# Rebuilt routing stages, and expert weights loaded four rows to a partition, in a macaron layer with two expert stages

## The chip, the cores and the metric

One core of one Trainium2 chip runs the kernel. The metric is device microseconds of one launch; lower is better. The engines are TensorE (PE in the profile; PEld is its weight load), VectorE (DVE), ScalarE (ACT), GpSimd (POOL) and SyncE (SP), and 16 DMA engines that all queues share. A name with a q behind it, such as SPq, is an engine's instruction queue issuing a transfer.

## What is computed

Three sublayers on x of 4 x 512 tokens by 128 features, all f32:

```python
x = x + 0.5 * ffn(_layernorm(x), router_W, router_b, W1, b1, W2, b2)
x = x + attn(_layernorm(x), ...)      # itself: linear attention, then a lookup-GELU FFN of 512
x = x + 0.5 * ffn(_layernorm(x), router_W, router_b, W1, b1, W2, b2)
```

`ffn` is a mixture of 8 experts with one expert taken per token. The logits are x times `router_W` plus `router_b`; the expert is the one with the largest softmax probability and its gate is that probability; the expert computes relu(x W1[e] + b1[e]) W2[e] + b2[e] with 512 hidden features. In `attn` each of the 4 batches of 512 tokens is summed over its tokens without an order, so the order of tokens inside a batch is free.

## The kernel before

The 2048 tokens are 16 tiles of 128 rows, in four groups of four tiles, a group being a batch. In each expert stage the tokens are sorted by expert: tokens of one expert fill tiles of 128 rows, 23 tiles at most, and a tile has one expert. The program is written by engine, each with its own block and its own hand-written order; semaphores tie them together.

**First routing (m = 0).** SP loads x by group (L374), the router weights and bias (L375, L376), the first biases (L377), the second biases (L378), the first weights of all experts (L379, 2 MB) and the second weights of one expert at a time (L381, eight of 256 KB, as four blocks of 128 rows, so that a partition gets four pieces of 512 bytes). Then come four small vectors for the attention stage (L386). TensorE turns x (`turn_xn`, L858) and forms the mean of the router weights (L1022), VectorE subtracts it (L1473) and forms the statistics of each group (`begin0`), GpSimd the reciprocal root (`normaliser`, L497 to L512). TensorE forms logits (`logits`), and VectorE picks the expert of each token in two halves of eight tiles (`pick`, L1229 to L1245). The normalised rows are made by ScalarE for groups 0 and 1 (`renormalise`, L701) and by VectorE for groups 2 and 3 (L1218, behind each pick), and stored to `xn_scratch` in HBM by ScalarE's queue (L706).

`ranks` on TensorE counts the tokens of the same expert ahead of each token, `route` on VectorE turns that into a place (tile and row), and `tile_list` into a code for each of the 23 tiles, from which the expert follows. VectorE takes `hits` (L1272), makes the codes (L1296), `inq`, and 16 one-hot tables `inr` of the row wanted (`row_hits`, L1258, two ahead of the codes and 14 behind); `sources` on TensorE multiplies them into the token for each place (L968), and `list_sources` (L1264) turns that into offsets. GpSimd makes the experts' list from the codes (L554 to L556). Then GpSimd gathers the rows of a tile from `xn_scratch` (L549), and SP copies the tile's first weights and biases from `ew` into a slot of `ewc_own` (L390). SP, TensorE and ScalarE each load the lists into registers by `load_list`.

**Expert stage.** For each tile k: `turn` (a transpose, L978), a copy to `xT` by VectorE (L1349), `up` (four products of 128x128 with the first weights as the stationary operand, L985), relu by ScalarE (L681), `down` (four products added up, L1000), and the second bias by VectorE (L1355). TensorE's order is written out: turn(k + 2), up(k + 1), down(k). SP's loop goes up to eight tiles ahead; behind weights 8 to 13 it issues the attention weights (L409). Rows go back through `slot_scratch`.

**Second routing (m = 1)** runs group by group behind the attention sublayer. GpSimd scatters each token's row with its statistics and logits to `row_scratch` at its place (`scatter_rows`, L609) and forms the last reciprocal root (L501) behind two of the four scatters of the third group. VectorE forms the codes (L1339), a clamped list of codes (L1340) and from them by two steps the experts (L1341 to L1343). ScalarE's queue loads the rows of the first eight tiles (L332), SP the weights and the later rows. Results are scattered to the output (L617). `keep_warm(n)` is n products of 128x128 by 128x512 on constants that nothing reads (L842).

The stationary operand of `up` is a block of 128 adjacent columns:

```python
last = mm(up_bank(k, c)[:, c * P:(c + 1) * P], ewc[t.ahead][:, c * P:(c + 1) * P],
          xT[:, t.slot, :], start=True, stop=True)
```

## Time and profile before

| | |
|---|---|
| Median of 3 runs | 213.46 us (212.7 to 213.64) |
| The profiled execution's own time | 212.89 us |
| Its span, first to last instruction | 211.2 us |
| Mean granted clock of TensorE | 0.967 |
| Busy: TensorE, VectorE, GpSimd, ScalarE | 189.4, 124.2, 119.6, 107.2 us |
| DMA: moved, mean rate | 40.26 MB, 191 GB/s |

The profiled execution is one run with the hardware profiler on. A busy time is the sum over the whole span and says nothing on which stage waits for which; the chain of waits follows the work back from the last instruction, and the timeline lists the instructions of a stretch. Matmul times in the timeline are pipelined ones: eight passes that take 0.89 us in the chain overlap, and each is longer than its share. "Issue" is time in which an engine waited for nothing that the profile shows, such as loading registers. L numbers are lines of the kernel before.

### The profile page before, as it was taken

How to read it: one execution, taken by the hardware profiler on the slowest of the kernel's cores; microseconds unless marked ns; L12 is line 12 of the kernel's file. 1: busy time of each engine (PE TensorE's matmuls, PEld its weight loads, DVE VectorE, ACT ScalarE, POOL GpSimd, SP SyncE). 2: the span in 40 equal slices, each digit the busy share in tenths (PEclk: the TensorE clock that was granted, in tenths of full speed). 3: DMA queues.
4: the chain of work that ended last, by engine and by line, in shares of the span. 5: the costliest groups of instructions: out<-in, count | busy, mean ns of one | idle time of the engine just before them, and what ended most of it. 6: DMA issues, size and time to landing. Idle time of an engine off the chain costs nothing.

```text
span 211.2 us, 4550 instructions
## 1 busy us (share of the span) xinstructions
PE 189.4 (90%) x1414; PEld 158.3 (75%) x1414; DVE 124.2 (59%) x528; ACT 107.2 (51%) x316; POOL 119.6 (57%) x186
## 2 busy tenths in 40 slices
PE   5997839999999978988989999989699999999992
PEld 1763329999999866776865769679334999999991
DVE  4688911222224583988797584767421777777762
ACT  2630005556655679756978852510300676667670
POOL 7871377774667437644786540857770155455544
PEclk9998888999999999999999999999958999999999
DMA  5799688889775221599970000011119828775700
GB/s 171 213 390 345 183 286 313 280 259 350 253 263 165 74 76 40 234 414 416 417 287 1 2 3 0 27 41 44 41 54 320 307 99 284 261 262 173 251 25 0
DMA packets 29752, 40.26 MB, mean 191 GB/s; under 512 B 4229, under 2 KB 20392, under 8 KB 28704
## 3 DMA queue, kind: packets, MB, share of 16 engines
q1 hardware_dynamic: 23968, 33.58, 44.4%
q0 software_dynamic: 2496, 4.76, 8.2%
q10 hardware_dynamic: 3264, 1.62, 2.7%
q8 instruction: 12, 0.20, 0.4%
q14 instruction: 12, 0.10, 0.1%
HBM read 10.78 MB, written 14.46 MB: 120 GB/s over the span
## 4 chain that ended last, share of the span: by engine, by line
PE 66%; POOL 11%; DVE 8%; issue 7%; DMA 4%; ACT 2%; SPq 1%; DVEq 0%; POOLq 0%
PE bank L985 19%; PE bank L1000 17%; PE bank L1122 7%; PE bank L842 6%; PE bank L1138 5%; POOL xnT L570 4%; PE bank L978 3%; POOL h L579 2%; DMA Xg<-xn_scratch,srcu 2%; DMA rb<-in_L_ffn_router_b_dram 2%; POOL ew L627 1%; PE bank L889 1%; DVE xn L1218 1%; PE bank L1087 1%; POOL pay L501 1%
## 5 line engine op out<-in xcount | busy, mean ns | idle before, releaser
L681 ACT ACTIVATE hT<-bank,ewc_own 128x128 f32<-128x128 f32 x184 | 52.5, 368 | 61.4 <-PE bank L985 60.5
L985 PE MATMUL bank<-xT,ewc_own 128*128 128x128 f32 x368 | 49.9, 280 | 0.4 <-DVE xT L1349 0.4
L1000 PE MATMUL bank<-ew,hT 128*128 x368 | 48.9, 276 | 0.0
L985 PEld LDWEIGHTS bank<-xT,ewc_own 128*128 128x128 f32 x368 | 45.9, 196 | 0.9 <-issue 0.9
L1000 PEld LDWEIGHTS bank<-ew,hT 128*128 128x128 f32 x368 | 44.8, 192 | 0.5 <-issue 0.5
L617 POOL DMA_INDIRECT out_dram<-ysb,eqrq x23 | 22.5, 978 | 29.0 <-DVE ysb L1359 26.9
L842 PE MATMUL bank<-ones_bf 128*128 128x512 bf16 x83 | 26.9, 464 | 3.3 <-POOL ident L466 2.6
L549 POOL DMA_INDIRECT Xg<-xn_scratch,srcu x23 | 22.0, 956 | 13.7 <-PE bank L978 6.2
L1355 DVE TENSOR_TENSOR ysb<-bank,ewc_own 128x128 f32<-128x128 f32 x23 | 6.6, 289 | 28.1 <-PE bank L1000 26.7
L609 POOL DMA_INDIRECT row_scratch<-pay,posu x16 | 15.8, 986 | 10.9 <-DVE posu L1317 7.6
L570 POOL DMA_INDIRECT xnT<-slot_scratch,posu x16 | 15.3, 957 | 10.1 <-DMA slot_scratch<-ysb 6.5
L842 PEld LDWEIGHTS bank<-ones_bf 128*128 128x128 bf16 x83 | 8.6, 118 | 13.0 <-issue 7.2
L1349 DVE COPY xT<-bank 128x128 f32<-128x128 f32 x46 | 13.0, 282 | 9.1 <-PE bank L978 9.1
L978 PE MATMUL bank<-ident,Xg 128*128 128x128 f32 x46 | 13.0, 282 | 4.0 <-DMA Xg<-xn_scratch,srcu 3.3
L1138 PE MATMUL bank<-w,actT 128*128 128x128 f32 x128 | 16.3, 278 | 0.0
L1138 PEld LDWEIGHTS bank<-w,actT 128*128 128x128 f32 x128 | 15.1, 192 | 0.0
L1122 PE MATMUL bank<-h1T,w 128*128 128x512 f32 x32 | 14.4, 592 | 0.0
L1359 DVE SCALAR_TENSOR_TENSOR ysb<-bank,gate,ysb 128x128 f32<-128x128 f32 x23 | 8.1, 350 | 10.3 <-PE bank L1000 10.2
L776 ACT ACTIVATE actT<-ewc_own 128x512 f32<-128x512 int16 x16 | 9.3, 621 | 8.0 <-DVE ewc_own L1545 8.0
L978 PEld LDWEIGHTS bank<-ident,Xg 128*128 128x128 f32 x46 | 6.7, 146 | 5.0 <-issue 2.3
L1122 PEld LDWEIGHTS bank<-h1T,w 128*128 128x128 f32 x32 | 5.8, 190 | 5.7 <-issue 5.5
L1545 DVE TENSOR_SCALAR ewc_own<-bank 128x512 int16<-128x512 f32 x16 | 10.0, 682 | 0.1
(226 smaller groups left out, 294.9 us busy)
## 6 DMA issues: line engine op xcount, KB each, us to landing
ewc_own<-ew SPq DMA_DIRECT2D x46, 322.0 KB, 3.1
row_scratch<-xn SPq DMA_DIRECT2D x8, 1024.0 KB, 10.6
ew<-in_L_ffn_W_dram SPq DMA_DIRECT2D x1, 2048.0 KB, 11.2
ew<-in_L_ffn_W_dram SPq DMA_DIRECT2D x8, 256.0 KB, 8.2
slot_scratch<-ysb SPq DMA_DIRECT2D x23, 64.0 KB
eqrq<-row_scratch SPq DMA_DIRECT2D x15, 70.0 KB, 2.4
x<-in_L_attn_x_dram SPq DMA_DIRECT2D x4, 256.0 KB, 3.7
xn_scratch<-xn ACTq DMA_DIRECT2D x4, 256.0 KB, 6.8
```

The source lines that it names most:

```text
L549: g.indirect_dma_start(out=Xg[:, k % UNROLL, :], out_offset=None, in_=xn_scr, in_offset=bass.IndirectOffsetOnAxis(ap=srcu[:, k:k + 1], axis=0)
L570: g.indirect_dma_start(out=Yg[:, t, :], out_offset=None, in_=here, in_offset=bass.IndirectOffsetOnAxis(ap=posu[:, t:t + 1], axis=0)).then_ ...
L609: g.indirect_dma_start(out=row_scr, out_offset=bass.IndirectOffsetOnAxis(ap=posu1[:, t:t + 1], axis=0), in_=pay[:, t, :], in_offset=None). ...
L617: g.indirect_dma_start(out=out_rows, in_=ysb[:, k, :], in_offset=None, bounds_check=TOK - 1, oob_is_err=False, out_offset=bass.IndirectOff ...
L681: last = A(hT[:, t.slot, c * P:(c + 1) * P], up_bank(k, c)[:, c * P:(c + 1) * P], ACT.Relu, scale=0.5 if m else 1.0, bias=ewc[t.ahead][:, ...
L842: mm(bank[2][:, :], ones_bf[:, :], bc(ones_bf[:, :].unsqueeze(1), [P, 4, P]), start=True, stop=True)
L978: nc.tensor.transpose(bank[t.parity][:, 0:P], Xg[:, t.ahead, :], ident[:, :]).then_inc(xg_T, 1)
L985: last = mm(up_bank(k, c)[:, c * P:(c + 1) * P], ewc[t.ahead][:, c * P:(c + 1) * P], xT[:, t.slot, :], start=True, stop=True)
L1000: last = mm(bank[4 + t.parity][:, 0:D], hT[:, t.slot, c * P:(c + 1) * P], ew[:, bass.ds(e[k], 1), W2_AT + c * D:W2_AT + (c + 1) * D].squee ...
L1122: mm(hidden_bank(c)[:, :], w1[:, c * P:(c + 1) * P], h1T[:, b % 2, :], start=True, stop=True).then_inc(u_ps, 1)
L1138: last = mm(row_bank(b, j)[:, j * P:(j + 1) * P], actT[:, b % 2, c, j * P:(j + 1) * P], w2[:, c, :], start=c == 0, stop=c == FC - 1)
L1349: v.tensor_copy(xT[:, t.slot, :], bank[t.parity][:, 0:P]).then_inc(xT_ready, 1)
```

## The change

Places and orders change; the arithmetic of the layer doesn't.

- A partition now holds four adjacent tokens of a group (2 KB of x in one piece) instead of one token of each tile; the tables of token numbers follow.
- The second weights are loaded four adjacent rows to a partition (one piece of 2 KB); chunk c of the hidden features is then every fourth feature, so `up` reads its stationary columns four apart, and the first biases are transposed the same way. Three of the eight loads are issued by ScalarE's queue, and the wait for all of them stands at the first `down`.
- First routing: router weights are loaded by ScalarE's queue, the shift for the normalisation is formed by VectorE, normalised rows by ScalarE (groups 0, 1, 3) and GpSimd (group 2); four one-hot tables are made by ScalarE in two operations each and two by GpSimd; one addition moves into a matmul; VectorE makes the experts' list by a shift of whole codes, and SP takes its experts from the codes in registers. TensorE loads its list ahead of `sources`.
- Counts of `keep_warm` change; `up(0)` goes ahead of `turn(1)` in the first expert stage as in the second.
- Second routing: one scatter instead of two ahead of the last reciprocal root; the experts' list in two steps; rows of the first five tiles by ScalarE's queue, of the next three by SP behind the weights of tile 2; SP waits until TensorE has loaded its list.
- The four small vectors of the attention stage go behind weights 14 to 17 in SP's loop.

```diff
--- before.py
+++ after.py
-BY_ACT = 2
+ROWS_BY_ACT = 4
+ROWS_BY_POOL = 2
+POOL_ROWS = 2
+W2_BY_ACT = 3
...
-    x_v = x_d.rearrange("b (t p) d -> p (b t) d", p=P)
+    x_v = x_d.rearrange("b (p j) d -> p b j d", j=GT)
     xn_scr = nc.dram_tensor("xn_scratch", [TOK, D], f32, kind="Internal").ap()
 
-    xn_scr_v = xn_scr.rearrange("(t p) d -> p t d", p=P)
+    xn_scr_v = xn_scr.rearrange("(b p j) d -> p b j d", b=NG, j=GT)
...
+        def expert_of(code):
+
+            return within(within(code - (code >> (TPE_BITS + 3)), NE * TPE - 1) >> TPE_BITS, NE - 1)
...
+        def load_w2(eng, experts):
+
+            for e in experts:
+                eng.dma_start(ew[:, e, W2_AT:EW].rearrange("p (c d) -> p c d", d=D),
+                              ew2_d[e, :, :].rearrange("(p c) d -> p c d", c=FC)).then_inc(w2_in, 16)
...
-                sp.dma_start(x[:, g * GT:(g + 1) * GT, :], x_v[:, g * GT:(g + 1) * GT, :]).then_inc(x_in[g], 16)
-            sp.dma_start(rw[:, :], rw_d).then_inc(rw_in, 16)
-            sp.dma_start(rb[:, :], rb_d.unsqueeze(0).broadcast_to([P, NE])).then_inc(rw_in, 16)
-            sp.dma_start(eb1r[:, :], eb1_d.rearrange("e (c p) -> (e c) p", p=P)).then_inc(eb_in, 16)
+                sp.dma_start(x[:, g * GT:(g + 1) * GT, :], x_v[:, g, :, :]).then_inc(x_in[g], 16)
+            sp.dma_start(rb[:, :], rb_d.unsqueeze(0).broadcast_to([P, NE])).then_inc(rb_in, 16)
+            sp.dma_start(eb1r, eb1_d).then_inc(eb_in, 16)
             sp.dma_start(ew[:, :, B2_AT:W2_AT], eb2_d.unsqueeze(0).broadcast_to([P, NE, D])).then_inc(ew_in, 16)
             sp.dma_start(ew[:, :, W1_AT:W1_AT + F], ew1_d.rearrange("e p f -> p e f")).then_inc(ew_in, 16)
-            for e in range(NE):
-                sp.dma_start(ew[:, e, W2_AT:EW].rearrange("p (c d) -> p c d", d=D),
-                             ew2_d[e, :, :].rearrange("(c p) d -> p c d", p=P)).then_inc(w2_in, 16)
+            load_w2(sp, range(NE - W2_BY_ACT))
             attention_weights = [(wq[:, :], wq_d), (wkv[:, 0:D], wk_d), (wkv[:, D:2 * D], wv_d), (wo[:, :], wo_d),
                              (w1[:, :], w1_d), (w2[:, :, :], w2_d.rearrange("(c p) d -> p c d", p=P))]
-            for j, v in enumerate((g1_d, b1_d, g2_d, b2_d)):
-                sp.dma_start(gb[:, j:j + 1], v.rearrange("(d a) -> d a", a=1)).then_inc(w_in, 16)
+            attention_weights += [(gb[:, j:j + 1], v.rearrange("(d a) -> d a", a=1))
+                                  for j, v in enumerate((g1_d, b1_d, g2_d, b2_d))]
...
-            sp.wait_ge(eid_ready, 1)
-            experts = load_list(sp, eid[0:1, 0:NT], NE - 1)
+            sp.wait_ge(whole_ready, 1)
+            codes = load_list(sp, codei[0:1, 0:NT], NE * TPE - 1)
...
-                load_weights(t, experts[k])
+                load_weights(t, expert_of(codes[k]))
...
-            sp.wait_ge(list_ready, 1)
-            experts = load_list(sp, lists[0:1, 0, :], NE - 1)
+            sp.wait_ge(codes_ready, 1)
+            codes = load_list(sp, lists[0:1, 0:NT], CODES - 1)
             sp.wait_ge(b2_halved, 1)
+            sp.wait_ge(experts_loaded, 1)
             for k in range(NT):
                 t = Tile(k)
-                if k == UNROLL:
-                    sp.wait_ge(codes_ready, 1)
-                    codes = load_list(sp, lists[0:1, 1, :], CODES - 1)
+                if k == FIRST:
                     for g in range(NG):
                         sp.wait_ge(scattered[g], 16 * GT)
+                    for n in range(SURE, UNROLL):
+                        load_rows(sp, Tile(n), codes[n])
...
+            def first_rstd(n):
+
+                ts = slice(n * GT, (n + 1) * GT)
+                pool.wait_ge(stats_ready, n + 1)
+                link(g.tensor_scalar(vin[:, n % 2, :, 0:1], mv[:, ts, 1:2], 1.0, EPS, ALU.mult, ALU.add))
+                g.tensor_tensor(out=rstd[:, ts, 0:1], in0=vin[:, n % 2, :, 0:1], in1=mhalf[:, :, 0:1], op=ALU.pow
+                                ).then_inc(rstd_ready, 1)
...
+            end_selectors()
             pool.wait_ge(const_ready, 2)
-            for at in range(NG):
-                normaliser(at)
-
+            for n in range(NG):
+                first_rstd(n)
+            step_selectors()
...
+            for t in range(POOL_ROWS * GT, (POOL_ROWS + 1) * GT):
+                last = g.tensor_scalar(xn[:, t, :], x[:, t, :], mv[:, t, 0:1], rstd[:, t, 0:1], ALU.subtract, ALU.mult)
+            last.then_inc(xn_by_pool, 1)
+
+            pool.wait_ge(rf_ready, 1)
+            for t in range(T - ROWS_BY_ACT - ROWS_BY_POOL, T - ROWS_BY_ACT):
+                g.tensor_scalar(inr[:, t, :], rowid[:, :], rf[:, t:t + 1], token1[:, t:t + 1], ALU.is_equal, ALU.mult
+                                ).then_inc(inr_by_pool, 1)
...
-                pool.wait_ge(code_ready, 1)
-                link(g.tensor_scalar(eidf[:, :], code[:, :], 1.0 / TPE, 0.5 / TPE - 0.5, ALU.mult, ALU.add))
-                link(g.tensor_scalar(eidf[:, :], eidf[:, :], MAGIC, MAGIC, ALU.add, ALU.subtract))
-                g.tensor_scalar(eid[:, :], eidf[:, :], NE - 1.0, None, ALU.min).then_inc(eid_ready, 1)
-                pool.wait_ge(xn_stored, 16 * NG)
+                for b in range(NG):
+                    pool.wait_ge(xn_stored[b], 16)
...
-                scatter_rows(b - 1, range(GT // 2))
+                ahead_of = GT // 2 if b + 1 < B else 1
+                scatter_rows(b - 1, range(ahead_of))
                 normaliser(LN_AT["m1", b] - 1)
-                scatter_rows(b - 1, range(GT // 2, GT))
+                scatter_rows(b - 1, range(ahead_of, GT))
...
+            def row_hits():
+
+                act.wait_ge(const_ready, 12)
+                act.wait_ge(rf_ready, 1)
+                for n, t in enumerate(range(T - ROWS_BY_ACT, T)):
+                    last = A(off_row[:, n, :], rowid[:, :], ACT.Abs, scale=-1.0, bias=rf[:, t:t + 1])
+                last.then_inc(off_ready, 1)
+                act.wait_ge(off_ready, 1)
+                for n, t in enumerate(range(T - ROWS_BY_ACT, T)):
+                    A(inr[:, t, :], off_row[:, n, :], ACT.Relu, scale=minus_token1[:, t:t + 1], bias=token1[:, t:t + 1]
+                      ).then_inc(inr_by_act, 1)
+
+            act.dma_start(rw[:, :], rw_d).then_inc(rw_in, 16)
             nc.scalar.preload_act_table_set("natural_log_exp_and_others")
-            take_xn(0, 0)
-            take_xn(0, 1)
+            for g in range(NG):
+                take_xn(0, g)
             renormalise(0)
-            take_xn(0, 2)
-            take_xn(0, 3)
             renormalise(1)
-            for g in range(BY_ACT):
-                store_xn(g)
+            store_xn(0)
+            store_xn(1)
+            renormalise(3)
+            store_xn(3)
+            store_xn(POOL_ROWS)
             exponentials()
-            for g in range(BY_ACT, NG):
-                store_xn(g)
+            row_hits()
+            load_w2(act, range(NE - W2_BY_ACT, NE))
             experts(0)
...
-            codes = load_list(act, lists[0:1, 1, 0:UNROLL], CODES - 1)
+            codes = load_list(act, lists[0:1, 0:SURE], CODES - 1)
             for g in range(NG - 1):
                 act.wait_ge(scattered[g], 16 * GT)
             for k in range(SURE):
                 load_rows(act, Tile(k), codes[k])
-            act.wait_ge(scattered[NG - 1], 16 * GT)
-            for k in range(SURE, UNROLL):
-                load_rows(act, Tile(k), codes[k])
...
-            keep_warm(WARM_START // 2)
+            keep_warm(5)
...
-                mm(R[:, NE:T * NE], ones_bf[:, :], spread(0), start=True, stop=False, skip_group_check=True)
+                mm(R[:, 0:T * NE], ones_bf[0:1, :], bc(ecapb[0:1, 0, :].unsqueeze(1), [1, T, NE]),
+                   start=True, stop=False, skip_group_check=True)
+                mm(R[:, NE:T * NE], ones_bf[:, :], spread(0), start=False, stop=False, skip_group_check=True)
...
-                        last = mm(up_bank(k, c)[:, c * P:(c + 1) * P], ewc[t.ahead][:, c * P:(c + 1) * P],
+                        last = mm(up_bank(k, c)[:, c * P:(c + 1) * P],
+                                  ewc[t.ahead][:, 0:F].rearrange("d (p c) -> d c p", c=FC)[:, c, :],
                                   xT[:, t.slot, :], start=True, stop=True)
...
+                    if m == 0 and k == 0:
+                        pe.wait_ge(w2_in, 16 * NE)
...
                 turn(0)
-                if m == 1:
-                    keep_warm(3)
-                    up(0)
-                    turn(1)
-                else:
-                    turn(1)
-                    up(0)
+                keep_warm(2 if m else 1)
+                up(0)
+                turn(1)
...
             turn_xn(0, 0)
+            pe.wait_ge(rw_in, 16)
+            mm(bank[4][:, 0:NE], avg[:, :], rw[:, :], start=True, stop=True).then_inc(rwmean_ps, 1)
             turn_xn(0, 1)
-            pe.wait_ge(rw_in, 32)
-            mm(bank[4][:, 0:NE], avg[:, :], rw[:, :], start=True, stop=True).then_inc(rwmean_ps, 1)
             for g in range(NG):
-                keep_warm(2)
                 if g + 2 < NG:
                     turn_xn(0, g + 2)
+                if g < 2:
+                    keep_warm(1)
                 logits(0, g)
-            pe.wait_ge(eb_in, 16)
-            nc.tensor.transpose(bank[7][:, 0:NE * FC], eb1r[:, :], ident[0:NE * FC, 0:NE * FC]).then_inc(eb1_T, 1)
-            keep_warm(8)
+                if g == 1:
+                    pe.wait_ge(eb_in, 16)
+                    for c in range(FC):
+                        last = nc.tensor.transpose(bank[7][:, c * NE:(c + 1) * NE],
+                                                   eb1r.rearrange("e (p c) -> e c p", c=FC)[:, c, :], ident[0:NE, 0:NE])
+                    last.then_inc(eb1_T, 1)
+            keep_warm(4)
             ranks()
+            tile_list()
             keep_warm(2)
-            tile_list()
-            keep_warm(WARM_ROUTE // 2)
-            sources()
-            keep_warm(WARM_GATHER // 2)
             pe.wait_ge(eid_ready, 1)
             e = load_list(pe, eid[0:1, 0:NT], NE - 1)
-            keep_warm(2)
-            pe.wait_ge(w2_in, 16 * NE)
+            sources()
+            keep_warm(10)
             experts(0, e)
...
-            keep_warm(WARM_ROUTE // 2)
+            keep_warm(4)
             pe.wait_ge(list_ready, 1)
-            e = load_list(pe, lists[0:1, 0, :], NE - 1)
-            keep_warm(12)
+            e = load_list(pe, lists[0:1, NT:2 * NT], NE - 1)
+            mm(bank[2][:, 0:P], ones_bf[:, :], ones_bf[:, :], start=True, stop=True).then_inc(experts_loaded, 1)
+            keep_warm(8)
             experts(1, e)
...
+            def first_shift(g):
+
+                ts = slice(g * GT, (g + 1) * GT)
+                dve.wait_ge(rstd_ready, g + 1)
+                v.scalar_tensor_tensor(out=shift[:, ts, 0:1], in0=rstd[:, ts, 0:1], scalar=-1.0, in1=mv[:, ts, 0:1],
+                                       op0=ALU.mult, op1=ALU.mult).then_inc(shift_ready, 1)
...
-                                     in1=bc(ecap[:, :].unsqueeze(1), [P, T, NE]), op=ALU.add))
-                v3_done = later(v.tensor_tensor(out=v3[:, :, :], in0=v3[:, :, :], in1=oh[:, :, :], op=ALU.mult))
-                dve.wait_ge(dve_chain, v3_done)
+                                     in1=oh[:, :, :], op=ALU.mult))
...
+                v.tensor_scalar(codei[:, :], code[:, :], NE * TPE - 1.0, None, ALU.min).then_inc(whole_ready, 1)
                 v.tensor_tensor(out=inq[:, :, :], in0=bc(code[:, :].unsqueeze(1), [P, T, NT]),
                                 in1=bc(qf[:, :].unsqueeze(2), [P, T, NT]), op=ALU.is_equal).then_inc(inq_ready, 1)
-                row_hits(range(2, T))
+                dve.wait_ge(whole_ready, 1)
+                v.tensor_scalar(eid[:, :], codei[:, :], TPE_BITS, None, ALU.arith_shift_right).then_inc(eid_ready, 1)
+                row_hits(range(2, T - ROWS_BY_ACT - ROWS_BY_POOL))
...
-                v.tensor_scalar(lists[:, 1, :], code[:, :], CODES - 1.0, None, ALU.min).then_inc(codes_ready, 1)
-                link(v.tensor_scalar(eidf[:, :], code[:, :], 1.0 / TPE, 0.5 / TPE - 0.5, ALU.mult, ALU.add))
-                link(v.tensor_scalar(eidf[:, :], eidf[:, :], MAGIC, MAGIC, ALU.add, ALU.subtract))
-                v.tensor_scalar(lists[:, 0, :], eidf[:, :], NE - 1.0, None, ALU.min).then_inc(list_ready, 1)
+                link(v.tensor_scalar(codei[:, :], code[:, :], NE * TPE - 1.0, None, ALU.min))
+                v.tensor_scalar(lists[:, NT:2 * NT], codei[:, :], TPE_BITS, None, ALU.arith_shift_right).then_inc(list_ready, 1)
+                v.tensor_scalar(lists[:, 0:NT], code[:, :], CODES - 1.0, None, ALU.min).then_inc(codes_ready, 1)
...
             pick(0, 0, 2)
-            renormalise(2)
+            first_shift(2)
+            dve.wait_ge(eb1_T, 1)
+            v.tensor_copy(ew[:, :, B1_AT:B2_AT], bank[7][:, 0:NE * FC].rearrange("p (c e) -> p e c", c=FC)
+                          ).then_inc(ebias_ready, 1)
             pick(0, 2, 2)
-            renormalise(3)
-            dve.wait_ge(eb1_T, 1)
-            v.tensor_copy(ew[:, :, B1_AT:B2_AT], bank[7][:, 0:NE * FC].rearrange("p (e c) -> p e c", c=FC)
-                          ).then_inc(ebias_ready, 1)
+            first_shift(3)
             route()
```

## Rows read from the trace of the kernel before

**Rows 1.** The page's busy us, share of the span and instructions.

```profile
PE 189.4 (90%) x1414; PEld 158.3 (75%) x1414; DVE 124.2 (59%) x528; ACT 107.2 (51%) x316; POOL 119.6 (57%) x186
```

**Rows 2.** Chain of waits, whole span: start us, length us, what.

```profile
15.73 0.33 DVE xn L1218 x2
...
24.39 0.85 issue
...
26.80 3.68 DMA Xg<-xn_scratch,srcu
...
30.99 1.71 PE bank L985 x8
...
36.19 0.89 PE bank L1000 x8
...
38.09 0.89 PE bank L1000 x8
...
89.74 2.26 POOL h L579 x4
```

**Rows 3.** Timeline, 0 to 26 us: start, length, engine, line, idle before.

```profile
6.00 1.04 POOL L507 TENSOR_TENSOR rstd<-vin,mhalf 128x4 f32<-128x4 f32 x1
...
7.39 1.64 ACT L701 ACTIVATE xn<-x,shift,rstd 128x128 f32<-128x128 f32 x4
...
7.71 0.16 DVE L1473 TENSOR_TENSOR rwc<-rw,bank 128x8 f32<-128x8 f32 x1 [1.46 <-PE bank L1022]
...
11.05 0.23 DVE L1229 TENSOR_TENSOR lg<-bank,rstd 128x64 f32<-128x64 f32 x1 [0.66 <-DVE mv L1211]
...
16.77 0.15 DVE L1272 COPY hits<-bank 128x1 f32<-128x1 f32 x1
...
20.00 0.18 DVE L1296 TENSOR_TENSOR code<-bank,tileid 128x23 f32<-128x23 f32 x1
...
20.67 3.20 DVE L1258 TENSOR_SCALAR inr<-rowid,rf,token 128x128 f16<-128x128 f16 x14
```

**Rows 4.** Timeline, 138 to 170 us, the second routing.

```profile
149.10 1.04 POOL L501 TENSOR_TENSOR pay<-vin,mhalf 128x4 f32<-128x4 f32 x1
...
154.94 0.18 DVE L1339 TENSOR_TENSOR code<-bank,tileid 128x23 f32<-128x23 f32 x1 [0.91 <-PE bank L961]
...
155.66 0.18 DVE L1343 TENSOR_SCALAR lists<-eidf 128x23 int32<-128x23 f32 x1
...
157.88 7.80 SPq L390 DMA_DIRECT2D ewc_own<-ew  x8
...
162.25 1.12 PE L985 MATMUL bank<-xT,ewc_own 128*128 128x128 f32 x8
```

**Rows 5.** Windows, TensorE: stretch, length, busy, clock, DMA share, GB/s.

```profile
30.00:31.00 1.00, 0.48 (x2) 0.50 0.72 241
```

**Rows 6.** The page's DMA issues; last column: us to landing.

```profile
ewc_own<-ew SPq DMA_DIRECT2D x46, 322.0 KB, 3.1
...
xn_scratch<-xn ACTq DMA_DIRECT2D x4, 256.0 KB, 6.8
```

**Rows 7.** Timeline, 24 to 50 us, SP's queue and TensorE.

```profile
25.49 1.86 SPq L390 DMA_DIRECT2D ewc_own<-ew  x3
...
28.75 0.30 PE L978 MATMUL bank<-ident,Xg 128*128 128x128 f32 x1 [1.87 <-DMA Xg<-xn_scratch,srcu]
```

**Rows 8.** Chain of waits, two rows with small moving operands.

```profile
17.20 0.55 PE bank L912 x14
...
127.36 0.85 PE bank L889 x8
```

**Rows 9.** Groups by line, shapes apart, VectorE: busy us, mean ns.

```profile
L1283 DVE TENSOR_REDUCE pos<-v 128x16 f32<-128x128 f32 x1 | 0.3, 286 | 0.0
...
L1320 DVE TENSOR_REDUCE ohsum<-oh 128x8 bf16<-128x96 bf16 x1 | 0.3, 320 | 0.0
...
L1320 DVE TENSOR_REDUCE ohsum<-oh 128x8 bf16<-128x64 bf16 x1 | 0.3, 261 | 0.0
```

122 lines of the change are left out of this document (67 added, 55 removed).

## The prediction

> **What bounds the kernel now.** The page's busy shares come first: TensorE is busy for 90% of the span, every other engine for under 60% [rows 1]. The chain of waits tells where that share is real. In both expert stages it repeats eight up passes and eight down passes, and from one tile's down to the next tile's down takes 38.09 - 36.19 = 1.90 us [rows 2]. A matrix product of 128x128 f32 is two passes, each with its own weight load; a tile has 17 passes with its transpose, so a pass takes 1.90 / 17 = 0.112 us. The 23 tiles of a stage cannot go faster than TensorE, and nothing in the change removes a pass there. What can move is when each stage starts. The same view names what leads there: normalisations of the token rows on VectorE [rows 2], a chain of small VectorE steps, a gather that starts 0.85 us after its list is made, and first up passes at half pace (eight in 1.71 us, 0.89 later) [rows 2]. The timeline gives the instants of that chain [rows 3] and of the second routing [rows 4]. The windows tell the clock: 0.50 of full in the first up passes, that is 1.2 of 2.4 GHz, after TensorE had mostly waited for the gathers [rows 5].
>
> **First routing, up to the pick.** VectorE waits 1.46 us for the mean of the router weights and works on it at 7.71 us [rows 3], since TensorE waits for the small router loads. The new kernel fetches the router weights on ScalarE's queue first and forms the mean after the first transposes, so the wait goes: 1.46 us earlier. Late next is the first group's reciprocal root on GpSimd, at 6.00 to 7.04 us [rows 3]: three selector builds ahead of it now follow it and it lost a step, 0.7 us, so it ends near 6.35, and with the shift formed from it on VectorE the third group's statistics begin at 6.66. Two groups took from 7.8 to 10.39 (11.05 less the 0.66 us for which the pick waited [rows 3]); with a second shift the statistics end at 6.66 + 2.6 + 0.2 = 9.46 and the first pick follows at once, since the logits come earlier too. A pick is seven steps like the one of 0.23 us [rows 3], 1.8 us with the hand-overs. Between the picks stood four normalisations, now on GpSimd and ScalarE; in their place stand a shift and the bias copy, 0.2 us each. The second pick ends at 9.46 + 1.8 + 0.4 + 1.8 = 13.46; before, the normalisations behind it began at 15.73 [rows 2]: 2.27 us gained.
>
> **From the pick to the tile list.** The count of hits is copied at 16.77 us, 1.04 after the pick, because four more normalisations stood in front [rows 3]. Without them a matmul and a 0.15 us copy remain, 0.32 us and a shift: it ends at 13.9 instead of 16.92, 3.02 us gained. One VectorE addition of 0.32 us goes from the ranks into a matmul of 128 columns that runs while TensorE waits for the hits, so it costs nothing; without that wait it would cost about 0.05 us. In all 3.34 us: the codes, made at 20.00 [rows 3], are made at 16.66.
>
> **From the codes to the gather.** VectorE did 14 row comparisons in 3.20 us, 0.229 each [rows 3]; eight are left behind the codes, 1.83 us, with two new small steps of 0.2 each in front or between. They end at 23.87 - 3.34 + 0.4 - 1.37 = 19.6 us. GpSimd takes two after four normalisations; at 2.26 / 4 = 0.57 us each [rows 2] it is at 16.2 when the rows are asked for, and done by 17.4. ScalarE takes four in two operations each; at 1.64 / 4 = 0.41 us [rows 3] they need 3.3 at most and about 2.5 if shorter for half types, and start once the third group's store is issued, near 17.1: done near 20. TensorE now loads its list of experts ahead of the 16 source products. Such a load took from 155.84 (end of the list) to 157.88 on SP's queue [rows 4], 2.0 to 2.2 us; the list is there at 17.85, so the products start near 20.05 and end near 20.65, before 24.12. What was hidden work becomes the last wait here by about half a microsecond. With the 0.85 us of issue behind the list the first gather starts at about 21.75 instead of 25.24: 3.5 us gained.
>
> SP's own list comes from the whole codes at about 17.1 and is loaded at 19.4; the first expert weights then land 3.1 us after their issue [rows 6], before they are needed at 26. SP no longer issues the four gain vectors ahead of it (first weights at 25.49 before [rows 7]); these go behind tiles 14 to 17, where three issues at 1.86 / 3 = 0.62 us each [rows 7] fill 1.86 of 1.90 us, and other loads already did that for six tiles. If a tile ran over, the eight tiles of lead would cover it. Of the second weights three experts wait on ScalarE's queue until its rows are done; they are wanted 7 us later.
>
> **Into the first tile.** The first transpose stays 3.51 us behind the gather (25.24 to 28.75 [rows 2, 7]). Before, up(0) then stood behind the second transpose; it now goes first, but the third transpose, which needs the third gather, stands ahead of up(1). The second gather, issued 1.56 us behind the first, lands at 26.80 + 3.68 = 30.48 [rows 2], 5.24 behind the first's start; the third is then there at 6.8 at most, and with a transpose and an up (0.12 and 0.89) down(0) starts at 7.8 at full clock, 8.5 with the ups at half, against 9.05 before (36.19 - 1.90 = 34.29 less 25.24). Ten warming products stand behind the sources now. I take 0.9 us gained, between 0.5 and 1.3. First stage: 3.5 + 0.9 = 4.4 us.
>
> **Second routing.** GpSimd's last root starts at 149.10 [rows 4] behind two scatters of the third group; with one of them behind it, 0.7 us earlier. The codes move from 154.94 to 154.2, the list of experts from 155.84 to 154.85 as two steps leave its path and one comes in, the list of codes only 0.3 (it is made last now), and with it the first request for token rows on ScalarE's queue, which loads three codes fewer first. TensorE's warming products between codes and stage go from 20 to 12, and it was through them only shortly before up(0) at 162.25 [rows 4]. SP is put behind TensorE's list by a new wait and issues its first weights at 157.3, landing 3.1 us later [rows 6]: 160.4, and up(0) cannot be earlier. I take 161.25, 1.0 us gained (0.3 to 1.6). The scatter moved back delays the last rows by 0.4 us; behind SP's wait for them stand three row loads and the weights of tile 3, which land at about 166.0 where up(3) wants them at 167.0.
>
> **The strided columns.** No row shows a stationary operand read four f32 apart. The nearest row of the same engine is the weight load of 128 packed f32 columns with only eight moving: eight in 0.85 us, 0.106 each, 0.83 ns a column [rows 8]; packed bf16 columns come in at 0.55 / 14 = 0.039 us a load [rows 8], so the array can take columns 2.7 times as fast as the f32 load gives them. The nearest strided read is VectorE's: the sums of picks, bf16 with eight elements or 16 bytes between, take 320 ns for 96 and 261 for 64, 1.84 ns an element above a fixed 143; a packed reduction takes 286 for 128 [rows 9], 1.1 ns an element above the same fixed part. So the ends are 0 (the load has room) and a doubled load of 0.212 us: 0.100 over the pass of 0.112, times 368 passes = 37 us. A gain has no reason. I take 0, by the engine's own rows, and keep the other end as a rival.
>
> **Sum.** 4.4 + 1.0 = 5.4 us. The profiled execution took 212.89 us (span 211.2), which is 0.57 below the median of 213.46. 212.89 - 5.4 = 207.5; against the median 208.1.
>
> **Rivals.** *The strided load decides.* Place: 184 up products of both stages, 368 loads. Every ns over the pass costs 0.37 us; 5.4 us are gone at 15 ns, a load of 0.127 us or 0.99 ns a column, a sixth more than now. Doubled, the time is 208.1 + 37 = 245. For it: VectorE's near doubling at exactly 16 bytes [rows 9], and that weight loads and passes are equally long now, so there is no slack. Against it: another engine's port, and the headroom of the bf16 loads [rows 8]. The Trainium skill (SBUF — State Buffer, Door 1) says that SBUF is read in lines of 16 bytes, that two reads from a line are needed for full speed, and lists four f32 as how far one may stride for free; by its first half this rival holds and gives the 245, by its list it does not. The trace bears the first half out for VectorE. Chance 0.17.
>
> *The store of the normalised rows becomes the wait.* Its third group now waits for GpSimd and is issued at about 16.4; such stores landed 6.8 us after their issue [rows 6]. Were that so again, the gather could start only at 23.2 + 0.9 = 24.1: 1.1 us gained there instead of 3.5, 210.5 us. Against it: fewer bytes are queued ahead, since three second weights come later and pieces are four times as long. Chance 0.15.
>
> *It does not do what it says*: transfers of the front are covered anyway and the clock gives back the rest, at half pace into both stages; 213 us. Chance 0.06.
>
> **How the numbers follow.** The forecast has 0.62. A measurement can tell about 0.5%, 1.07 us. Faster are the forecast and the store rival, 0.77; same 0.06; slower 0.17. The range leaves out the strided load and small tails: 205.0 below, if the first token rows land 0.9 us earlier, both stages open at full clock (0.4 and 0.6), TensorE's list does not bind (0.5) and half the spread of the three runs (0.5) falls the same way; 212.8 above, with the store rival and part of the last case.
>
> **What would show it.** A gather at 21 to 22.5 us, the tile list's codes at about 16.7, up(0) of the second stage at about 161, and a tile period that stays at 1.90 us. A period above 1.95 breaks the strided term; a gather wait that a store ends shows the second rival; codes later than 17.5 break the first two parts.

## The result, and the profile after

The changed kernel takes 256.82 us (median of 10 runs, 255.45 to 257.53); the kernel before took 213.62 us beside it (10 runs). The ratio is 1.2013, with an interval of 1.1983 to 1.2043: 43 us slower, where 5.4 us faster was forecast. The profiled execution took 255.05 us with a span of 253.3, 42.1 more than before's 211.2.

The page comes first. Its busy line, and the groups of the two expert products (busy us, mean ns of one, idle before):

```profile
PE 229.0 (90%) x1391; PEld 201.0 (79%) x1391; DVE 121.4 (48%) x518; ACT 112.2 (44%) x328; POOL 122.9 (49%) x185
...
L1046 PE MATMUL bank<-xT,ewc_own 128*128 128x128 f32 x368 | 93.5, 397 | 0.5 <-DVE xT L1413 0.3
L1046 PEld LDWEIGHTS bank<-xT,ewc_own 128*128 128x128 f32 x368 | 89.3, 327 | 1.8 <-issue 1.8
...
L1064 PEld LDWEIGHTS bank<-ew,hT 128*128 128x128 f32 x368 | 45.5, 194 | 0.2
```

TensorE's share is 90% as before [rows 1], so the share says nothing; its busy time rose by 39.6 us with 23 instructions fewer, and its weight loads' by 42.7. Only one of the two groups is to blame: the up products (line 1046), whose weights are now read four apart, with a mean of 327 ns a load against 194 for the down products (line 1064), whose weights are packed. These means hold some waiting in the pipeline, so the price is read from the chain of waits, in the steady part of the first expert stage (start us, length us, what):

```profile
60.94 0.89 PE bank L1064 x8
61.83 0.11 PE bank L1039
61.94 1.86 PE bank L1046 x8
63.80 0.89 PE bank L1064 x8
```

Eight down passes take 0.89 us, as before [rows 2]; eight up passes take 1.86. A pass is 0.2325 us instead of 0.112, and from one down to the next it is 63.80 - 60.94 = 2.86 us instead of 1.90. Over the 46 tiles of both stages that is 46 x (1.86 - 0.89) = 44.6 us, more than the whole loss. What the routings did must be read apart from it. The first routing, from the timeline (start, length, engine, line, idle before and its releaser):

```profile
10.17 0.23 DVE L1285 TENSOR_TENSOR lg<-bank,rstd 128x64 f32<-128x64 f32 x1 [1.03 <-PE bank L943]
...
14.88 0.16 DVE L1335 COPY hits<-bank 128x1 f32<-128x1 f32 x1 [0.30 <-PE bank L952]
...
15.43 0.90 PE L968 MATMUL bank<-oh,ones_bf 128*128 128x112 bf16 x14
...
18.40 0.18 DVE L1358 TENSOR_TENSOR code<-bank,tileid 128x23 f32<-128x23 f32 x1
...
19.19 0.16 DVE L1365 TENSOR_SCALAR eid<-codei 128x23 int32<-128x23 int32 x1
...
21.84 0.58 PE L1029 MATMUL bank<-inq,inr 128*128 128x23 f16 x16 [2.51 <-DVE inr L1314]
...
23.57 1.25 POOL L591 DMA_INDIRECT Xg<-xn_scratch,srcu  x1 [1.96 <-DVE srcu L1327]
```

The codes come at 18.40 (20.00 before [rows 3]) and the gather at 23.57 (25.24 before, 24.39 + 0.85 [rows 2]). The second routing:

```profile
171.51 0.18 DVE L1404 TENSOR_TENSOR code<-bank,tileid 128x23 f32<-128x23 f32 x1 [0.71 <-PE bank L1017]
...
172.10 0.18 DVE L1406 TENSOR_SCALAR lists<-codei 128x23 int32<-128x23 int32 x1
...
178.24 0.26 PE L1248 MATMUL bank<-ones_bf 128*128 128x128 bf16 x1 [4.94 <-issue]
178.84 2.08 SPq L408 DMA_DIRECT2D ewc_own<-ew  x3
...
182.14 2.10 PE L1046 MATMUL bank<-xT,ewc_own 128*128 128x128 f32 x8
```

From the start of the step that writes the list of experts (L1406) to the product behind TensorE's load of it are 6.14 us, most of them "issue", a wait for nothing that the profile shows; SyncE's first weights wait for that product by the new semaphore. From list to up(0) it is 10.04 us, against 162.25 - 155.66 = 6.59 before [rows 4].

### The profile page after: what moved, and what is told of

The parts are those of the page before. It is cut to its first block, busy times and chain, and to the rows that moved or that the text cites. A ratio compares the mean times of both kernels' runs of the same rounds, so it can differ in the third digit from the quotient of the medians.

```text
span 253.3 us, 4508 instructions
## 1 busy us (share of the span) xinstructions
PE 229.0 (90%) x1391; PEld 201.0 (79%) x1391; DVE 121.4 (48%) x518; ACT 112.2 (44%) x328; POOL 122.9 (49%) x185
## 4 chain that ended last, share of the span: by engine, by line
PE 73%; POOL 8%; issue 8%; DVE 7%; ACT 2%; DMA 1%; POOLq 0%; DVEq 0%
PE bank L1046 32%; PE bank L1064 14%; PE bank L1184 5%; PE bank L896 5%; PE bank L1200 4%; POOL xnT L609 3%; PE bank L943 2%; PE bank L1039 2%; POOL h L618 2%; PE bank L912 1%; POOL ew L666 1%; DVE inr L1314 1%; PE bank L1149 1%; POOL pay L533 1%; PE bank L1125 1%
## 5 line engine op out<-in xcount | busy, mean ns | idle before, releaser
L1046 PE MATMUL bank<-xT,ewc_own 128*128 128x128 f32 x368 | 93.5, 397 | 0.5 <-DVE xT L1413 0.3
L1046 PEld LDWEIGHTS bank<-xT,ewc_own 128*128 128x128 f32 x368 | 89.3, 327 | 1.8 <-issue 1.8
L1064 PE MATMUL bank<-ew,hT 128*128 x368 | 48.7, 276 | 0.0
L1064 PEld LDWEIGHTS bank<-ew,hT 128*128 128x128 f32 x368 | 45.5, 194 | 0.2
L896 PE MATMUL bank<-ones_bf 128*128 128x512 bf16 x55 | 20.9, 512 | 2.6 <-POOL ident L485 2.6
L896 PEld LDWEIGHTS bank<-ones_bf 128*128 128x128 bf16 x55 | 6.1, 124 | 9.0 <-issue 5.3
L1432 DVE TENSOR_SCALAR Xg<-eqrq 128x128 f32<-128x128 f32 x23 | 7.7, 338 | 3.4 <-DMA eqrq<-row_scratch 3.4
```

The source lines that it names most:

```text
L896: mm(bank[2][:, :], ones_bf[:, :], bc(ones_bf[:, :].unsqueeze(1), [P, 4, P]), start=True, stop=True)
L1064: last = mm(bank[4 + t.parity][:, 0:D], hT[:, t.slot, c * P:(c + 1) * P], ew[:, bass.ds(e[k], 1), W2_AT + c * D:W2_AT + (c + 1) * D].squee ...
```

## The experiments

Two questions were open: is the strided read alone the loss, and by what rule; and why the routings, even without it, gain nothing. Line numbers are those of the changed kernel unless said otherwise.

**The change without the stride (e1).** Everything stays, but the second weights come in their old layout and the columns are packed (the first biases are transposed to match; dots stand for lines left out here and below):

```diff
-  ew2_d[e, :, :].rearrange("(p c) d -> p c d", c=FC)
+  ew2_d[e, :, :].rearrange("(c p) d -> p c d", p=P)
...
-  ewc[t.ahead][:, 0:F].rearrange("d (p c) -> d c p", c=FC)[:, c, :],
+  ewc[t.ahead][:, c * P:(c + 1) * P],
...
```

> The changed kernel with the stationary columns of up packed again (second weights back to four pieces of 512 bytes a partition, first biases to match); everything else of the change stays. Theory (the strided weight load alone made it slower): a tile takes 2.87 us in the changed kernel and 1.90 before, 0.97 more, 46 tiles, 44.6 us; the period comes back to 1.90 and the time to 256.8 - 44.6 = 212.2, so the rebuilt routings are worth about 1.4 us, not the 5.4 forecast. Rival A (the routings are worth what was forecast, the period accounts for less than all): 208. Rival B (the rebuilt routings cost time too, for instance by the new wait of SP in the second one): above 214.

Measured: 214.84 us against 213.19, ratio 1.0052 (1.0025 to 1.008), span 213.3, up passes 0.89 again. So the stride is the loss, and the rest of the change is no gain but about half a per cent of loss. The chain of waits of this kernel shows the first stage:

```profile
16.48 6.13 DMA xn_scratch<-xn
...
23.57 4.34 DMA Xg<-xn_scratch,srcu
...
28.97 2.04 PE bank L1046 x8
...
31.70 2.05 PE bank L1046 x8
```

The store of the normalised rows lands 6.13 us after its issue and ends the wait for the gather; the first gathered rows need 4.34 us; and the first two tiles' up products run in 2.04 us instead of 0.89, at a granted clock of 0.50, that is 1.2 of 2.4 GHz. The second routing has the slow load of the changed kernel (timeline):

```profile
153.83 0.36 DVE L1406 TENSOR_SCALAR lists<-codei 128x23 int32<-128x23 int32 x1
...
160.09 0.26 PE L1248 MATMUL bank<-ones_bf 128*128 128x128 bf16 x1 [5.03 <-issue]
```

**The stride alone (e5).** The kernel before, with only the new layout of the second weights and the strided columns (in the weights' products and in the biases' transposes):

```diff
-  ew2_d[e, :, :].rearrange("(c p) d -> p c d", p=P)
+  ew2_d[e, :, :].rearrange("(p c) d -> p c d", c=FC)
...
-  ewc[t.ahead][:, c * P:(c + 1) * P],
+  ewc[t.ahead][:, 0:F].rearrange("d (p c) -> d c p", c=FC)[:, c, :],
...
```

> The kernel before with only the second weights loaded four rows to a partition, the stationary columns of up four apart and the first biases to match. Theory (0.121 us more a pass, 368 passes): 213.2 + 44.5 = 257.7, less at most 1 us for the shorter load. Rival (the price needs the rebuilt order around it): under 250.

Measured: 254.52 us (two runs), ratio 1.1957 (1.1874 to 1.204), span 252.8. Its chain, in its own line numbers (985 is up, 1000 down):

```profile
61.61 1.86 PE bank L985 x8
63.48 0.89 PE bank L1000 x8
```

Undone in one kernel and done alone in the other, the stride accounts for the loss from both sides: 256.82 - 214.84 = 42.0 us and 254.52 - 213.15 = 41.4 us. Both are a little under 44.6, and the first stage falls short in both profiles: its end (the mark explained below) comes 107.33 - 89.38 = 17.95 us later in the one pair and 109.88 - 89.74 = 20.14 in the other, where 23 tiles at 0.97 would be 22.3. In the first pair the clock has a part in it, 0.50 until 34 us in e1 and full from 27.5 in the changed kernel; that in both a part of the longer passes lies beside waits that were there anyway is argued, not shown.

**By what rule (e2, e3, e4, e6).** Two rows to a partition, and so columns two apart, is a smaller form of the same change (the loads of the second weights and the biases follow it):

```diff
-  ewc[t.ahead][:, c * P:(c + 1) * P],
+  ewc[t.ahead][:, 0:F].rearrange("d (h p c) -> d h c p", h=2, c=2)[:, c // 2, c % 2, :],
...
```

> The changed kernel with second weights two rows to a partition (two pieces of 1 KB) and stationary columns two apart, 8 bytes; computes the layer. Line theory (a load pays for each 16-byte line from which it takes only one column): two columns lie in a line, so the pass stays 0.112 us, the period 1.90 and the time is that of the packed kernel, 212. Gap theory (any columns that are not adjacent come one at a time at the strided price): period 2.87, time 256.

Three and five apart were taken with the changed kernel's other lines as they are, only to read the price of the pass, since they multiply by other columns than the layer asks for; the edit for three (`c:c + 636:5` stands there for five):

```diff
-  ewc[t.ahead][:, 0:F].rearrange("d (p c) -> d c p", c=FC)[:, c, :],
+  ewc[t.ahead][:, c:c + 382:3],
```

> The changed kernel reading stationary columns three apart (12 bytes); it takes other columns than the layer asks for, so the hidden features are others. Line theory: of four columns two share a line and two have one each, so the load lies between, about (0.106 + 0.233) / 2 = 0.17 us a pass, period about 2.4, time about 233. Threshold theory (free below 16 bytes, doubled from there): period 1.90, time 212. Gap theory: period 2.87, time 256.

> The changed kernel reading stationary columns five apart (20 bytes), other columns than the layer asks for. Line and threshold theory: one column a line, as at four: period 2.87, time 256. If the four-apart price came from columns falling on the same place of each line or the same bank, five apart would be faster: period under 2.6. If the price grows with the bytes passed over: period above 3.0.

In the last one the up columns are packed and the down product's moving operand is read four apart, again other columns than the layer asks for:

```diff
-  ew[:, bass.ds(e[k], 1), W2_AT + c * D:W2_AT + (c + 1) * D].squeeze(1),
+  ew[:, bass.ds(e[k], 1), W2_AT:EW].squeeze(1).rearrange("p (d c) -> p c d", c=FC)[:, c, :],
```

> The packed kernel with the moving operand of down (the second weights) read four columns apart; it multiplies by other columns than the layer asks for. If the line theory holds for every read of TensorE: a down pass goes from 0.112 to about 0.23 us as the strided load did, period 2.87, time 259. If it belongs to the weight load alone: period 1.90, time 215.

The times were 215.01 us for two apart (ratio 1.0073, 1.0043 to 1.0104), 235.41 for three, 251.35 for five and 254.13 for the moving operand (one time each for the last three). One line of each kernel's chain of waits, in this order, two apart:

```profile
61.39 0.94 PE bank L1046 x8
```

three apart:

```profile
60.45 1.39 PE bank L1046 x8
```

five apart:

```profile
61.07 1.77 PE bank L1046 x8
```

and the moving operand four apart, with the packed up product behind it:

```profile
60.71 1.81 PE bank L1064 x8
62.63 0.89 PE bank L1046 x8
```

Per pass: packed 0.112 us, two apart 0.118, three 0.174, four 0.2325, five 0.221. Count the 16-byte pieces of a row in which 128 columns lie: 32, 64, 96, 128, 128. From 96 to 128 pieces the time goes as their number, 0.174 / 96 and 0.2325 / 128 giving 1.81 and 1.82 ns a piece; 64 pieces would be 0.116, just over the packed pass of 0.112, and 0.118 was measured (0.05 us for eight passes, 46 x 0.05 = 2.3 us in the whole kernel). So in these five a read pays by the piece, down to half density it is all but hidden behind the pass, and five apart it is no dearer than four (five even 5% cheaper, for which no run here has a reason). A rule that charges strides as such would have made two apart slower and five slower than four. The moving operand, measured four apart alone, pays nearly the same, 1.81 / 8 = 0.226.

**Where the routings' gain went: TensorE's list (e7, e8, e9, e12).** In e1 TensorE's load of 23 expert numbers takes 6 us in the second routing, 153.83 to 160.09 above; here as below, from the start of the step that writes the list to the start of the next product. First suspect: ScalarE's loads of token rows, issued meanwhile.

```diff
+  act.wait_ge(experts_loaded, 1)
   for k in range(SURE):
       load_rows(act, Tile(k), codes[k])
```

> The packed kernel with one wait more: ScalarE's queue issues the first five row loads of the second expert stage only after TensorE has loaded its list. In the packed kernel TensorE gets from the list (154.19 us) to its next product at 160.09, 5.9 us, where the kernel before needed 2.2. Theory (the five row loads, issued from 155.32 to 157.74 while TensorE still loads, hold its register loads up): TensorE is through at about 156.5, up(0) comes at about 161 instead of 164.4, time 214.8 - 3.5 = 211.3. Rival (the place of the list in its table, or the loading itself, is slow): TensorE is through at 160 as before, the rows come later, up(0) at about 164.5, time 215.

Measured: 214.3 us, ratio 1.0059 (1.0015 to 1.0103). In its timeline (numbers one higher in the later lines) the rows are issued behind the product, at 159.39, and the load takes 5.98 us, for 6.26 in e1:

```profile
152.90 0.19 DVE L1407 TENSOR_SCALAR lists<-codei 128x23 int32<-128x23 int32 x1
...
158.88 0.27 PE L1249 MATMUL bank<-ones_bf 128*128 128x128 bf16 x1 [4.63 <-issue]
159.39 2.99 ACTq L354 DMA_DIRECT2D eqrq<-row_scratch  x5
```

That suspect falls. Next: the place in the table. The changed kernel writes the codes into the first 23 columns and the experts behind them; e8 swaps the halves, for the steps that write them and for ScalarE as well.

```diff
-  e = load_list(pe, lists[0:1, NT:2 * NT], NE - 1)
+  e = load_list(pe, lists[0:1, 0:NT], NE - 1)
...
-  codes = load_list(sp, lists[0:1, 0:NT], CODES - 1)
+  codes = load_list(sp, lists[0:1, NT:2 * NT], CODES - 1)
...
```

> The packed kernel with the experts' list in the first half of the table and the codes in the second, as in the kernel before. Theory (row loads hold TensorE's register loads up): no difference beyond ScalarE's and SP's own loading, TensorE through at about 160, time 214.8. Rival (an odd place in the table is slow to load): TensorE through at 156.5, time 211.5.

Measured: 213.6 us, ratio 0.997 (0.9915 to 1.0024), span 211.0. The timeline:

```profile
153.82 0.35 DVE L1406 TENSOR_SCALAR lists<-codei 128x23 int32<-128x23 int32 x1
153.91 0.28 DVE L1407 TENSOR_SCALAR lists<-code 128x23 int32<-128x23 f32 x1
...
156.51 0.26 PE L1248 MATMUL bank<-ones_bf 128*128 128x128 bf16 x1 [1.34 <-issue]
...
159.55 2.09 SPq L408 DMA_DIRECT2D ewc_own<-ew  x3
...
162.12 1.16 PE L1046 MATMUL bank<-xT,ewc_own 128*128 128x128 f32 x8 [1.39 <-DMA ewc_own<-ew]
```

The slowness changed hands. TensorE has its list after 2.69 us; now SyncE, which reads the second half, issues its first weights only 5.6 us after the step that writes its codes (L1407) begins. ScalarE, which takes five of these codes, issues its rows 1.99 us after that step's start, for 1.40 in e1. So the second half is slow for all three engines that read it here. It begins 92 bytes into the row; e9 makes the table 64 columns wide and begins the experts at column 32, with the order of the changed kernel:

```diff
-  lists = sb("lists", [P, 2 * NT], i32)
+  lists = sb("lists", [P, 64], i32)
...
-  e = load_list(pe, lists[0:1, NT:2 * NT], NE - 1)
+  e = load_list(pe, lists[0:1, 32:32 + NT], NE - 1)
...
```

> The packed kernel (e1) with the tile table 64 columns wide and the expert numbers beginning at its column 32 instead of 23. Theory (a list that begins in the middle of an even piece of memory loads slowly, whichever engine reads it): TensorE's load in the second routing falls from 5.0 to about 2.3 us, as when it read the first half, while SyncE's stays fast; TensorE's next product starts at about 156.5 instead of 160.1, up(0) at about 161, and the time is 211 to 212 us. Rival (whichever list is read second, or by a second engine at once, is slow): nothing changes, the product stays near 160.1 and the time near 214.5.

And e12 begins them at column 24 of the wide table, one past the narrow table's 23:

```diff
-  e = load_list(pe, lists[0:1, 32:32 + NT], NE - 1)
+  e = load_list(pe, lists[0:1, 24:24 + NT], NE - 1)
...
```

> The kernel of e9 with the expert numbers beginning at column 24 of the wide table instead of 32, one column past the packed kernel's 23. Theory (only the odd start, 92 bytes in, was slow): as in e9, TensorE's next product 2.2 to 2.7 us after the list is written, time near 211 us. Rival (the place matters more coarsely, or e9's gain came from the width of the table or from an early full clock in its first stage): the load takes 5 us again, or it is short and the time still stands near 214.

Measured: e9 210.84 us (210.07 to 211.67), ratio 0.9859 (0.9813 to 0.9906); e12 211.36 us, ratio 0.9912 (0.9872 to 0.9952). The timeline of e9:

```profile
152.65 0.36 DVE L1406 TENSOR_SCALAR lists<-codei 128x23 int32<-128x23 int32 x1
...
155.34 0.22 PE L1248 MATMUL bank<-ones_bf 128*128 128x128 bf16 x1 [2.19 <-issue]
...
155.90 2.09 SPq L408 DMA_DIRECT2D ewc_own<-ew  x3
...
159.58 1.16 PE L1046 MATMUL bank<-xT,ewc_own 128*128 128x128 f32 x8 [1.75 <-DMA ewc_own<-ew]
```

Both loads are short now: 2.69 us for TensorE (in e12 as well, 152.43 to 155.12), and at most 3.16 for SyncE (152.74, where L1407 starts, to 155.90). Both kernels beat the one before, by 1.4% and 0.9%, but not by the list alone: e9's span is 4.2 us under e1's, where list to up(0) gives 3.6 and its first stage, which had the full clock earlier and which the edit does not touch, 1.2 (behind up(0) 0.6 is lost again). In e12 the first stage had it early too, so e12 does not settle the rival that names it; the 2.69 us do not hang on it. One column further is enough, in the wider table. The two wide tables do not tell whether the start counts or where the table then lies as a whole; that the first half of the narrow one is quick speaks for the start. Why such a load is slow no view shows.

**Relieving the first gather (e10, e11).** e10 is e9 with three more of the eight second-weight loads put behind the store of the rows, on ScalarE's queue; e11 is e10 with TensorE's list load moved behind the source products, the second edit here (both keep e9's table):

```diff
-  W2_BY_ACT = 3
+  W2_BY_ACT = 6
...
-  e = load_list(pe, eid[0:1, 0:NT], NE - 1)
   sources()
+  e = load_list(pe, eid[0:1, 0:NT], NE - 1)
```

> The same as e9, and six instead of three of the eight second-weight loads issued by ScalarE's queue behind the store of the normalised rows, instead of ahead of it by SyncE's. Theory (the store lands late because these loads fill the DMA engines): it lands in about 3 instead of 6 us, the gather goes from 23.6 to about 22.3, where TensorE's list load and the source numbers set it, and the time is 1 us under e9, if the second weights land before the first tile needs them at about 33. Rival (the bytes only change places, the first gathered rows or the second weights come later): up(0) and the time stay as in e9.

> The same as e10, and in the first routing TensorE multiplies out the source numbers before it loads its list of experts instead of behind it. Theory (with the store out of the way the list load is the last wait ahead of the gather): the gather starts about 0.5 us before e10's and up(0) with it, since the load then runs beside the gather. Rival (the rows of the routing, not the load, set the sources): gather as in e10, time within 0.3 us of it.

Measured: e10 215.45 us, ratio 1.0028 (0.9985 to 1.0071), and e11 213.99, ratio 1.0007 (0.9974 to 1.004); both lose what e9 had won. In e10 the stores do land sooner, 3.6 us in the page's list of transfers where e9 has 4.8 and e1 6.4. But in e9 no store ended the wait for the gather any more, the source numbers did, at 25.06, so there was little to win: e10's gather is at 24.62, and the rows it fetches are turned 6.72 us later, for 3.51 in e9. The timeline of e10:

```profile
24.62 1.25 POOL L591 DMA_INDIRECT Xg<-xn_scratch,srcu  x1 [1.95 <-DVE srcu L1327]
...
31.34 0.47 PE L1039 MATMUL bank<-ident,Xg 128*128 128x128 f32 x1 [3.57 <-DMA Xg<-xn_scratch,srcu]
```

The bytes only changed places, as the rival had it: six second weights instead of three are now issued behind the stores and ahead of the gather, from 20.49 us on, and the DMA share is 1.10 from 28 to 30. TensorE then idles, and the windows (stretch, length, busy of PE, PEld, DVE, ACT, POOL, then clock, DMA share, GB/s) tell at which clock the stage then begins. e10, then e1, then e9:

```profile
28.00:36.00 8.00, 4.28 (x16) 3.25 (x17) 0.80 (x3) 1.14 (x4) 6.05 (x7) 0.50 0.70 216
```

```profile
28.00:36.00 8.00, 7.62 (x41) 6.59 (x42) 1.28 (x5) 2.43 (x9) 6.17 (x7) 0.62 0.76 262
```

```profile
28.00:36.00 8.00, 6.49 (x53) 5.89 (x54) 1.85 (x7) 3.43 (x12) 6.17 (x7) 1.00 0.76 249
```

In e9 TensorE waits 0.59 us for the first rows between its warming products and the transpose and has the full clock from 28 us on; in e1 it waits 1.88 and stays at 0.50 until 34; in e10 it waits 3.57 and is at 0.50 for all eight microseconds. The order suggests that the wait decides, but in e9 the clock rose before the wait began. Its timeline, and a window (same columns):

```profile
23.78 4.20 PE L896 MATMUL bank<-ones_bf 128*128 128x512 bf16 x10
...
28.57 0.33 PE L1039 MATMUL bank<-ident,Xg 128*128 128x128 f32 x1 [0.59 <-DMA Xg<-xn_scratch,srcu]
```

```profile
26.00:30.00 4.00, 3.08 (x13) 1.21 (x12) 0.56 (x2) 0.00 (x0) 3.09 (x4) 0.80 0.55 180
```

A mean of 0.80 with full clock at the end is full clock from 27.6 on, while the ten products ran until 27.98. In e7 the same products ended at 26.66 and the clock rose about 27.1, inside a wait of 1.36 us; in e1 and e10 they ended at 26.07 and 27.77, still at 0.50. Why the clock rises behind the same products in some kernels and not in others stays open.

In e11 the gather starts 1.83 us before e10's. One microsecond of that was there before the move: the codes are made at 18.45 for 19.45, since the last logits took 2.80 us in e10 and 1.95 in e11. From the codes to the gather it is 4.34 us for 5.17, so the move is worth 0.83 us. But TensorE's load of the list now lasts 5.2 us:

```profile
26.89 4.28 PE L896 MATMUL bank<-ones_bf 128*128 128x512 bf16 x10 [5.23 <-issue]
```

The warming products stand behind it and the first transpose comes only at 31.01. This list is a tile of its own, read in 2.5 us where the load stands ahead of the products. The start in the row does not explain this second slow load, and no run was made for it: it stays open.

## Why the prediction was wrong

Two marks make the parts comparable between profiled executions, in us: the first GpSimd normalisation of the attention stage (89.74 before [rows 2], the end of all that the first stage sets) and the list of experts.

| kernel | mark | mark to list | list to up(0) | span |
|---|---|---|---|---|
| before | 89.74 | 65.92 | 6.59 | 211.2 |
| after | 107.33 | 64.77 | 10.04 | 253.3 |
| e5, stride alone | 109.88 | | | 252.8 |
| e1, packed | 89.38 | 64.45 | 10.55 | 213.3 |
| e7, rows after list | 87.75 | 65.15 | 10.52 | 212.3 |
| e8, lists swapped | 89.41 | 64.41 | 8.30 | 211.0 |
| e9, start at 32 | 88.22 | 64.43 | 6.93 | 209.1 |
| e12, start at 24 | 87.98 | 64.45 | 6.48 | 209.4 |

**The strided columns: the step that failed.** It stood as "I take 0, by the engine's own rows". The row taken for nearest was a load of the same engine, packed; it shows how fast the array takes columns, not how fast they are fetched. The row that was set aside, VectorE's read with 16 bytes between elements at 1.84 ns an element [rows 9], comes within about 1% of the price, 1.82 ns for a column alone in its 16 bytes; that both have one cause is not shown. "Another engine's port" was no ground against it. The rival had mechanism, place and direction, at a chance of 0.17: forecast 37 us, measured 368 x (0.2325 - 0.112) = 44.3 us. It fell short because it doubled a load of 0.106 to 0.212, while the strided load takes 0.2325 for the whole pass. The point from which it decides, a load longer than its pass, was right too: two apart stays at 0.118. (A load of 0.127 us is a fifth over one of 0.106, not a sixth.)

The Trainium skill (SBUF — State Buffer, Door 1) speaks of lines of 16 bytes with two reads from each for full speed, and lists four f32 as free. The runs agree with its first half, on weight load and moving operand alike, and not with its list: four apart costs 0.2325 us a pass, two apart 0.118.

**First stage: 4.4 us forecast.** By the mark, e1 gained 0.36, e9 1.52, e12 1.76; with the stride in both, e5 to after, 2.55. These differences are largely the clock's: e7 changes nothing in e1's first stage and starts its first transpose at 28.02, e1 at 27.95, but it had the full clock from about 27.1 us instead of 34 and gained 1.99. The picks were right in kind, but the logits bound: the first pick waited 1.03 us for TensorE and began at 10.17 instead of 9.46, the hits were copied by 15.04 instead of 13.9, the codes made at 18.40 instead of 16.66. From the hits to the codes it was no faster than before, 3.52 us for 3.23, where 2.9 was forecast. What the working left out there is the clock: before it was full until 19.5 us; in after it fell to 0.50 at 13.9, while TensorE waited 1.26 us for the second pick, and the 14 rank products took 0.90 us, for 0.60 in the timeline of before. Whether the change or the execution made it fall is open: e5, with the old routing, has 0.50 from 13.7 to 17.0 us. TensorE's list load was the last wait ahead of the sources, as forecast, and a little longer: 2.5 us from the list to the first product, for 2.0 to 2.2. So the gather came at 23.57 instead of 21.75. That the load bound is shown by e11, which without it ahead of the sources is 0.83 us shorter from codes to gather. The other part, "Into the first tile", came and went with the clock: in e1 the first two tiles' up products run at half pace, in e9 at full; the edits of e9 do not touch that stage. The store rival (its price 24.1 for the gather) was half right: in e1 a store ends the wait, at 23.57; in after the sources do, at the same instant. The rival of 213 us, the clock giving back the gain, had a chance of 0.06 and was half right as well: e1 goes into its first stage at half pace, not into its second.

**Second routing: 1.0 us forecast.** The way to the list was mis-sized on the safe side: from the mark it is 1.15 to 1.5 us shorter. What stands behind it failed. The load was priced by SyncE's row, 2.0 to 2.2 us from the list's end, and took in after 5.96 from there to the next product, so that list to up(0) grew by 10.04 - 6.59 = 3.45 us and SyncE's new wait passed it on to the weights. With the table's start moved, e9 and e12 have 6.93 and 6.48 there, and mark to up(0) is 1.2 and 1.6 us shorter than before, close to the 1.0 of the forecast.

In sum, the 48.7 us from 208.1 to 256.82 are 42.0 for the stride (256.82 - 214.84) and 6.7 for the routings (214.84 - 208.1), which instead of gaining 5.4 us lost a little over 1. The range's lower end does not follow from its own terms: 0.9 + 0.4 + 0.6 + 0.5 + 0.5 = 2.9 off 208.1 is 205.2, not 205.0; nothing hangs on it.

## What to carry to other kernels

Before a layout is turned for the sake of transfers, count the 16-byte pieces that a matrix operand's columns then lie in: here 64 pieces for 128 columns were nearly free, and 96 and 128 cost 1.8 ns each in every pass (on the moving operand only 128 were measured). When an operation lacks its own row, take the row that shares the step in question, fetching from the same memory, even if it is another engine's. A wait put behind an engine's list of register loads should be priced by that list's own load, and where a list starts is worth a look: beginning it at byte 96 or 128 of a wider row instead of byte 92 took 4.1 and 3.6 us off the way from list to first tile here. And a gain of a microsecond or two in one profile is not yet the edit's: two kernels with the same first stage, e1 and e7, end it 1.6 us apart, by the clock.

## What was not expected of the hardware

A load of 23 numbers that begins 92 bytes into the row of a table took TensorE about 6 us until its next product, against 2.69 for one that begins with the row or 96 or 128 bytes into it; SyncE took 5.6 for the same half. A similar load of 5.2 us in the first routing of e11, from a tile of its own, has no explanation here. Behind the same ten warming products the granted clock rose to full at 27.6 us in e9, before they had ended, at about 27.1 in e7, inside a wait of 1.36 us, and in e1, whose products ended at 26.07, only at 34; the trace does not show why.
